# Angles in turns, a kernel stored in halves, and rotary tables on VectorE between evictions

**Trace summary.** How to read it: one execution, slowest core, us unless ns; L and a number is a source line. 1 busy time by engine, 2 the same in 40 slices (tenths; PEclk the granted TensorE clock), 3 DMA queues, 4 the chain that set the end, 5 groups by cost and what they waited for, 6 DMA issues and landing times. The chain is left out here.

```text
span 1612.0 us, 30668 instructions
## 1 busy us (share of the span) xinstructions
PE 1473.5 (91%) x8307; PEld 1216.8 (75%) x8307; DVE 1011.8 (63%) x2577; ACT 649.4 (40%) x1806; POOL 785.8 (49%) x876
## 2 busy tenths in 40 slices
PE   0779879899979999999899999989999999899998
PEld 0658757688868888888788788768888888787777
DVE  8534565277757777777653278657777777535443
ACT  1011123176645555555411266545555555322211
POOL 7922142165666666766440166666666667200300
PEclk9879979999989999999999999989999999999999
DMA  3540021410047777777521410067777777411201
GB/s 110 190 164 1 12 99 59 138 52 33 26 131 207 209 208 208 206 208 207 160 68 39 138 47 26 26 180 201 211 209 204 207 208 207 145 52 30 92 26 39
DMA packets 190472, 200.88 MB, mean 125 GB/s; under 512 B 26483, under 2 KB 150547, under 8 KB 189140
## 3 DMA queue, kind: packets, MB, share of 16 engines
q1 hardware_dynamic: 163396, 118.31, 24.0%
q0 software_dynamic: 27024, 81.95, 17.5%
HBM read 189.59 MB, written 10.57 MB: 124 GB/s over the span
## 5 line engine op out<-in xcount | busy, mean ns | idle before, releaser
L1522 POOL DMA_INDIRECT vb<-in_vrows,vidx x256 | 246.8, 964 | 116.6 <-issue 68.1
L1667 DVE CUSTOM_DVE_ANT_0 smin<-sps,mask 128x576 f32<-128x576 f32 x256 | 193.6, 756 | 153.6 <-PE sps L1546 135.0
L1574 PE MATMUL ops<-pT,vb 128*128 128x128 f32 x2048 | 270.2, 275 | 0.0
L1409 POOL TENSOR_TENSOR qc<-qc,qs 128x256 f32<-128x256 f32 x160 | 158.5, 1011 | 223.4 <-DVE qs L1389 223.2
L1619 ACT COPY pT<-tps 128x512 f32<-128x512 f32 x256 | 149.8, 585 | 284.8 <-PE tps L1556 255.6
L1574 PEld LDWEIGHTS ops<-pT,vb 128*128 128x128 f32 x2048 | 248.7, 192 | 0.0
L1517 POOL DMA_INDIRECT kq<-in_kpages,kidx x186 | 188.2, 1012 | 87.9 <-POOL vidx L1510 50.1
L1630 ACT ACTIVATE pm<-smin,low 128x544 f32<-128x544 f32 x256 | 191.8, 749 | 37.2 <-DVE low L1667 36.3
L1544 PE MATMUL sps<-kq 128*128 128x288 f32 x512 | 172.9, 420 | 9.8 <-DMA kq<-in_kpages 6.2
L1556 PE MATMUL tps<-cst,pm 128*128 128x128 f32 x1024 | 157.0, 276 | 8.7 <-DVE pm L1687 7.7
L1275 PE MATMUL pq<-wh,x3h 128*128 128x512 f32 x384 | 158.8, 414 | 4.3 <-PEq L173 4.3
(11 more groups left out here) (332 smaller groups left out, 2714.9 us busy)
## 6 DMA issues: line engine op xcount, KB each, us to landing
kq<-in_kpages SPq DMA_DIRECT2D x832, 64.0 KB
kq<-in_wqkv SPq DMA_DIRECT2D x48, 256.0 KB, 3.1
toep<-scratch_kpad SPq DMA_DIRECT2D x16, 512.0 KB, 4.7
worw<-in_wo SPq DMA_DIRECT2D x28, 256.0 KB, 2.7
rtab<-scratch_ropetab SPq DMA_DIRECT2D x2, 2048.0 KB, 10.8
scratch_vnew<-qc SPq DMA_DIRECT2D x64, 64.0 KB, 1.8
vn<-scratch_vnew SPq DMA_DIRECT2D x64, 64.0 KB, 1.9
vb<-in_vrows,vidx POOLq DMA_INDIRECT x256
```

Source lines behind the costliest of these rows:

```text
L1409: half = pool.tensor_tensor(cos_part[:, :, o], cos_part[:, :, o], sin_part[:, :, 1 - o], ALU.add)
L1522: pool.indirect_dma_start(vb[:, s, c, :], None, vrows, bass.IndirectOffsetOnAxis(vidx[:, s, c:c + 1], 0)).then_inc(v_in[s], 16)
L1574: last = pe.matmul(ops[:, s, h * P:(h + 1) * P], vb[:, s, c, h * HD:(h + 1) * HD], pT[:, us, c * P:(c + 1) * P], start=(h == 0 and c == 0) ...
L1667: dve.tensor_tensor_reduce(out=sm[:, us, :].rearrange("p (j n) -> p j n", j=2), in0=sps[:, us, :, 0:CA], in1=mask[:].rearrange("p (j n) -> ...
```

**Old kernel.**

| what | us |
|---|---|
| time, median of 3 | 1618.76 |
| the profiled execution's own time | 1613.79 |
| its span | 1612.0 |
| PE busy | 1473.5 (91%) |
| DVE busy | 1011.8 (63%) |
| ACT busy | 649.4 (40%) |
| POOL busy | 785.8 (49%) |
| convolution stage | 0 to about 95 |
| mean granted TensorE clock | 0.969 |

**Task.**

```python
def _get_kernel(log_dt, C, log_A_real, A_imag, length):      # 32 heads, 64 modes, length 512
    dt = jnp.exp(log_dt)
    Cc = C[..., 0] + 1j * C[..., 1]
    A = -jnp.exp(log_A_real) + 1j * A_imag
    dtA = A * dt[:, None]
    Ct = Cc * (jnp.exp(dtA) - 1.0) / A
    P = dtA[:, :, None] * jnp.arange(length, dtype=jnp.float32)
    K = 2.0 * jnp.einsum('hn,hnl->hl', Ct, jnp.exp(P)).real
    return K
# y = causal convolution of u (32 sequences here) with K, + u * D, masked by length

def _rope(t, pos):                                           # needs cos and sin of pos * inv_freq
    inv_freq = 1.0 / THETA ** (jnp.arange(0, D, 2, dtype=jnp.float32) / D)
    freqs = pos[..., None].astype(jnp.float32) * inv_freq
    cos = jnp.cos(freqs)[:, :, None, :]
    sin = jnp.sin(freqs)[:, :, None, :]
    t1, t2 = (t[..., :D // 2], t[..., D // 2:])
    return jnp.concatenate([t1 * cos - t2 * sin, t2 * cos + t1 * sin], axis=-1)
```

**Modification.** It does five things.

1. The angles are counted in turns. One multiplication by 1/2π on the small table replaces it on all columns; the fold is a rounding and a subtraction, and ScalarE's sine takes the scale and the phase. Three long passes with a split 2π and the final clamp go. Small angles, coarse angles and fine angles have semaphores of their own, and so have their sines.
2. The part of the coefficients that needs no sine is made by GpSimd, and the rest is reshaped into fewer, wider operations. Coefficients are multiplied into the sines, and only their sum by the magnitude.
3. The kernel's matmuls, eviction and store go in two halves of 16 heads; the first Toeplitz loads wait for the first half alone.
4. The fold of the rotary angles and the table products move from GpSimd to VectorE, one operation between two evictions of the convolution. GpSimd keeps the first product, the gathers and the store.
5. In routing, GpSimd splits one chunk of the weights after each token tile, and the loads follow in the same order.

The diff, cut to its core:

```diff
-def reduce_angles(link, dve, theta, turns, phases, spare=None):
...
-    link(dve.tensor_scalar(turns, turns, MAGIC, None, ALU.add))
-    link(dve.tensor_scalar(turns, turns, MAGIC, None, ALU.subtract))
-    for part in (TWO_PI_1, TWO_PI_2, TWO_PI_3):
-        if spare is None:
-            link(dve.scalar_tensor_tensor(out=theta, in0=turns, scalar=-part, in1=theta, op0=ALU.mult, op1=ALU.add))
...
+    def angles(self, dve, between):
+        k, NA, ang, turns = self.k, self.NA, self.ang, self.turns
+        link = Link(dve, self.tab_steps)
+        TS, STT = dve.tensor_scalar, dve.scalar_tensor_tensor
+        dve.wait_ge(self.ang_made, 2)
+        link(TS(turns[:, 0:NA], ang[:, 0:NA], k.c("halfpi"), INV_2PI, ALU.add, ALU.mult))
+        between()
+        link(TS(turns[:, NA:], ang[:, NA:], INV_2PI, None, ALU.mult))
+        between()
+        link(TS(turns[:], turns[:], MAGIC, None, ALU.add))
+        between()
+        link(TS(turns[:], turns[:], MAGIC, None, ALU.subtract))
+        between()
+        link(STT(out=ang[:], in0=turns[:], scalar=-TWO_PI_1, in1=ang[:], op0=ALU.mult, op1=ALU.add))
+        between()
+        link(STT(out=ang[:], in0=turns[:], scalar=-TWO_PI_2, in1=ang[:], op0=ALU.mult, op1=ALU.add))
+        between()
+        link(STT(out=ang[:], in0=turns[:], scalar=-TWO_PI_3, in1=ang[:], op0=ALU.mult, op1=ALU.add))
+        between()
+        link(TS(ang[:, 0:NA], ang[:, 0:NA], k.c("halfpi"), None, ALU.add))
+        between()
+        TS(ang[:], ang[:], PI_IN, -PI_IN, ALU.min, ALU.max).then_inc(self.ang_ready, 1)
+        between()
+        link(TS(self.nw[:, 0:2, :], self.nw[:, 0:2, :], -SCALE, None, ALU.mult))
+        return link
+
+    def tables(self, dve, link, between):
...
+        dve.wait_ge(self.trig3_done, 1)
+        link(dve.tensor_scalar(self.ang[:, NA:], self.turns[:, NA:], -1.0, None, ALU.mult))
...
+        for j, (lo, hi) in enumerate(((cos, cos), (sin, neg), (cos, cos), (sin, neg))):
+            for part, src in ((slice(0, HALF), lo), (slice(HALF, HD), hi)):
+                between()
+                dve.tensor_tensor(tab[:, j, :, part], src, bc(self.nw[:, j, part], 1, TILES), ALU.mult).then_inc(self.tab_ready, 1)
...
-            sp.wait_ge(kern_kept, 1)
-            sp.dma_start(kpad_dst, ksb[:].rearrange("a (h b) -> a h b", b=B_N)).then_inc(kpad_out, 16)
-            sp.wait_ge(kpad_out, 32)
+            for j in range(2):
+                heads = slice(j * NS // 2, (j + 1) * NS // 2)
+                sp.wait_ge(kern_kept, j + 1)
+                sp.dma_start(kpad_dst[:, heads, :], ksb[:].rearrange("a (h b) -> a h b", b=B_N)[:, heads, :])\
+                    .then_inc(kpad_out[j], 16)
+            sp.wait_ge(zero_out, 16)
+            sp.wait_ge(kpad_out[0], 16)
             for s in range(0, RING, 2):
                 sp.dma_start(toep[:, s:s + 2, :], dram["toeplitz"](s)).then_inc(toep_in[s // 2], 16)
+            sp.wait_ge(kpad_out[1], 16)
...
-            act.wait_ge(angle_ready, 1)
-            act.activation(trig[:], theta[:], ACT.Sin).then_inc(trig_done, 1)
+            act.wait_ge(const_in, 16)
+            act.wait_ge(half_turn, 1)
+            act.activation(htrig[:, 0, :], hturn[:, 0, :], ACT.Sin, scale=-TURN, bias=k.c("quarter"))
+            act.activation(htrig[:, 1, :], hturn[:, 1, :], ACT.Sin, scale=-TURN).then_inc(half_trig, 1)
+            for j in range(2):
+                act.wait_ge(x_turn, j + 1)
+                cols = slice(NY + j * NX, NY + (j + 1) * NX)
+                act.activation(trig[:, cols], turns[:, cols], ACT.Sin, scale=-TURN, bias=k.c("angle")[:, j:j + 1]).then_inc(x_trig, 1)
+            act.wait_ge(y_turn, 1)
+            act.activation(trig[:, 0:NY], turns[:, 0:NY], ACT.Sin, scale=-TURN, bias=k.c("angle")[:, 0:1]).then_inc(y_trig, 1)
             rotary.sines(act)

         @block.gpsimd
         def _(pool):
-            rotary.tables(pool, const_in)
+            link = Link(pool, coef_steps)
+            cri, mre, im = s4in[:, 3:5, :], dm[:, 1, :], s4in[:, 2, :]
+            pool.wait_ge(half_ready, 1)
+            link(pool.tensor_tensor(cross[:, 0], cri, bc(mre, 1, 2), ALU.mult))
...
+            pool.tensor_tensor(norm[:, 2, :], norm[:, 0, :], norm[:, 1, :], ALU.add).then_inc(dcoef_ready, 1)
+            rotary.indices(pool, const_in)
...
+            link(TT(sx.rearrange("p (h a) -> p h a", a=A_N), bc(base[:, 0, :], 2, A_N), av, ALU.mult))
             for j in range(2):
...
+                cols = turns[:, NY + j * NX:NY + (j + 1) * NX]
+                link(TS(cols, sx, k.c("phase")[:, j:j + 1], MAGIC, ALU.add, ALU.add))
+                STT(out=cols, in0=cols, scalar=MAGIC, in1=sx, op0=ALU.subtract, op1=ALU.subtract).then_inc(x_turn, 1)
+            link(TT(sy.rearrange("p (h b) -> p h b", b=B_N), bc(base[:, 0, :], 2, B_N), bv, ALU.mult))
+            link(TS(turns[:, 0:NY], sy, k.c("phase")[:, 0:1], MAGIC, ALU.add, ALU.add))
+            STT(out=turns[:, 0:NY], in0=turns[:, 0:NY], scalar=MAGIC, in1=sy, op0=ALU.subtract, op1=ALU.subtract).then_inc(y_turn, 1)
...
+            for j, ex in enumerate((ex1, ex2)):
+                dve.wait_ge(x_trig, j + 1)
+                TT_(ex[:], trigx[j], bc(coef[:, j, :], 2, A_N), ALU.mult)
+            TT_(ex1[:], ex1[:], ex2[:], ALU.add)
             dve.wait_ge(mag_done, 1)
...
+            TT_(xx[:], ex1[:], magx, ALU.mult)
+            dve.wait_ge(y_trig, 1)
+            for j in range(2):
+                cols = slice(j * NY // 2, (j + 1) * NY // 2)
+                STT(out=ey[:].rearrange("p h b -> p (h b)")[:, cols], in0=trig[:, cols], scalar=k.c("sign"),
+                    in1=mag[:, cols], op0=ALU.mult, op1=ALU.mult).then_inc(xy_ready, 1)
...
+            evict()
+            tab_link = rotary.angles(dve, evict)
+            for _ in range(4):
+                evict()
+            rotary.tables(dve, tab_link, evict)
+            for _ in range(NS - 22):
+                evict()
...
-            body(0, True)
-            split_first(pool, 0)
-            with pool.Fori(1, TILES // 2) as it:
-                body(it, False)
-            split_first(pool, 1)
+            for t in range(TILES):
+                pool.wait_ge(x2_ready, t + 1)
+                if t >= 2:
+                    pool.wait_ge(x3_ready, t - 1)
+                pool.tensor_tensor(x2b[:, t % 2], x2[:, t % 2], bb2[:], ALU.add).then_inc(x2b_ready, 1)
+                split_first(pool, t // KC, t % KC)
```

More of the change, by code:

```diff
@@ L78, in constants @@
     put("avals", (A_STEP * np.arange(A_N))[None])
-    put("phase", np.where(p < MODES, np.float32(math.pi / 2), 0)[:, None])
-    put("phase2", np.where(p < MODES, np.float32(math.pi), np.float32(math.pi / 2))[:, None])
+    phases = np.stack([np.where(p < MODES, 0.25, 0.0), np.where(p < MODES, 0.5, 0.25)], 1).astype(np.float32)
+    put("phase", phases)
+    put("angle", phases * np.float32(TURN))
+    put("quarter", np.float32(0.25) * np.float32(TURN))
     put("halfpi", np.float32(math.pi / 2))
@@ L226, in tables @@
         link(pool.tensor_scalar(k.table[:], k.table[:], 0.0, float(PAGES - 1), ALU.max, ALU.min))
[L227 to L248, removed]
+        for idx, cols, rows, offset in ((k.kpage, NB * PG, HD, "prow"), (k.vrow, NB * VC, PS, "smod")):
+            f = self.spare[:, 0:cols]
             link(pool.tensor_copy(f, idx[:]))
@@ L278, in s4_phase @@
     dta = sb("dta", [P, 2, NS])
-    sm = sb("sm", [P, 12, NS])
-    theta = sb("theta", [P, NT])
+    sm = sb("sm", [P, 4, NS])
+    cross = sb("cross", [P, 2, 2, NS])
+    norm = sb("norm", [P, 3, NS])
+    dcoef = sb("dcoef", [P, 2, NS])
+    base = sb("base", [P, 2, NS])
+    hturn = sb("hturn", [P, 2, NS])
+    htrig = sb("htrig", [P, 2, NS])
+    grow = sb("grow", [P, 2, NS])
+    prod = sb("prod", [P, 2, 2, NS])
+    coef = sb("coef", [P, 2, NS])
+    steps = sb("steps", [P, NY + NX])
     turns = sb("turns", [P, NT])
@@ L374, in _ @@
             TT(magx, bc(dta[:, 0, :], 2, A_N), av, ALU.mult).then_inc(expo_ready, 1)
[L375 to L378, removed]
-            for j in range(2):
[L380 to L386, removed]
+            link(TS(base[:, 0, :], dta[:, 1, :], INV_2PI, None, ALU.mult))
+            link(TS(base[:, 1, :], dta[:, 1, :], 0.5 * INV_2PI, None, ALU.mult))
+            link(TS(hturn[:, 0, :], base[:, 1, :], 0.25, None, ALU.add))
+            link(TS(hturn[:, 0, :], hturn[:, 0, :], MAGIC, None, ALU.add))
+            link(TS(hturn[:, 1, :], base[:, 1, :], MAGIC, None, ALU.add))
+            STT(out=hturn[:], in0=hturn[:], scalar=MAGIC, in1=bc(base[:, 1, :], 1, 2), op0=ALU.subtract,
+                op1=ALU.subtract).then_inc(half_turn, 1)
+            sy, sx = steps[:, 0:NY], steps[:, NY:]
+            link(TT(sx.rearrange("p (h a) -> p h a", a=A_N), bc(base[:, 0, :], 2, A_N), av, ALU.mult))
+            for j in range(2):
+                cols = turns[:, NY + j * NX:NY + (j + 1) * NX]
[4 more added lines that the diff above has]
```

(123 more changed lines are left out.)

75 lines of the change are left out of this document (35 added, 40 removed).

**After the run.** Run time went down by 1.6%.

The changed kernel takes 1594.57 us (median of 4 runs, 1593.71 to 1596.57) against 1619.1 us (median of 4 runs, 1616.82 to 1623.93). The ratio is 0.9838 with a 95% interval of 0.9817 to 0.9858: 24.5 us less by the medians. The profiled execution of the changed kernel has a span of 1592.3 us, that of the kernel before 1612.0 us, so these two traces differ by 19.7 us only.

A forecast was written before the change was run, and what follows sets the result against it. In the first 95 us nothing overlaps the chain making the convolution kernel. An earlier start, mostly removed hole and possible store wait net some 23 us, routing 1 us: 1595 us, range 1588 to 1603.

The forecast's parts named there:

- The operands are ready near 24.5 us, 19 less: Convolution kernel's chain on VectorE: about 17 us remain where 36 stood, so TensorE's first product operands come 19 us sooner.
- Halves take another 1 to 2 us off: Convolution kernel's store: storing it in halves takes 1 to 2 us more off the wait before the convolution.
- Under 1 us of stall from VectorE's table work: Convolution: 7 us of angle work and eight 0.69 us table products over 22 evictions stall TensorE under 1 us.
- The hole mostly goes, and the stage waits 2 to 4 us for the table's store: Convolution's end: table store starts near head 21, behind almost all Toeplitz loads; 4.25 us hole mostly goes, 2 to 4 us wait possible.
- The sum of the stage, 23 us: Convolution stage: net gain of some 23 us from earlier start, hole and store together.
- the earlier start: Convolution: TensorE starts it near 35.5 us, 20 us earlier.
- 13, 10 and 2 us could cancel the gain: Strongest counter-case: evictions at 1.6 us a head (13), table store wholly exposed (10), routing slowed (2); 1621 us.
- Routing: 1 us less, plus or minus 2: Routing: spreading GpSimd's weight splits relieves the last pair of tiles, gives part to the others; 1 us less, plus or minus 2.

**Why the prediction was right in its sum, and which steps missed.**

The prediction said 1595 us, from 23 us less in the convolution stage and 1 in routing. Measured were 1594.57 us, a ratio of 0.9838 (0.9817 to 0.9858). The mechanism was right, and that the number came within half a microsecond is luck: halving the kernel gave more than forecast, the tables' store gave nothing, routing gave 4.8 us in the traces and not 1, and a stage that the prediction left out took 4.6 us back.

**The main cause** is the shorter chain that makes the convolution kernel while TensorE stands idle, together with the move of the rotary tables that let the stage end when the chain did. TensorE's first operands are ready at 25.8 us in place of 43.7, its convolution starts at 35.0 in place of 55.9, and the stage is over at 72.7 in place of 95.4. With the large angles folded in radians again the operands were ready 10.5 us later, the stage ended 10.6 us later and the kernel took 1600.81 us. With the tables back on GpSimd the stage ended 11.0 us later, at 83.7, though TensorE was done at 63.8, and the kernel took 1603.41 us. With nothing but the tables' move the stage took 92.6 us and the kernel 1611.35. In the traced stage the move gives 2.8 to 7.1 us by itself and 11.0 once the chain is short; by the medians it gives 8.4 us (4.4 to 11.3) by itself and 8.8 once the chain is short, so that it is worth more behind a short chain is not shown by the times.

The turns account for 10.5 us of the earlier operands. With the angles in radians the product `xx` was still ready at 35.5 us where the kernel before had it at 43.7: these 8.2 us came with what that run kept, the small angles' sines of their own and the coefficients remade and in part on GpSimd. How they divide among these was not tested.

**"The operands are ready near 24.5 us, 19 less": held.** It was 25.8, 17.9 less. Most of the miss is VectorE waiting beside GpSimd. The change puts GpSimd's first product of the rotary angles earlier, at 12.3 us. Timeline of the changed kernel:

```profile
11.53 0.49 DVE L426 TENSOR_SCALAR turns<-steps,cst 128x512 f32<-128x512 f32 x1
...
12.29 2.54 POOL L202 TENSOR_TENSOR ang<-pos,cst 128x512 f32<-128x512 f32 x2
...
12.66 1.27 DVE L426 TENSOR_SCALAR turns<-steps,cst 128x512 f32<-128x512 f32 x1
13.97 1.41 DVE L427 SCALAR_TENSOR_TENSOR turns<-turns,steps 128x512 f32<-128x512 f32 x1
```

The first and the third line are the same operation, 0.49 us alone and 1.27 beside GpSimd; the fourth took 0.69 us in its other execution. That is 1.5 us on the chain. In the run with the tables on GpSimd, where this product came at 28.9 us, `xx` was ready 1.4 us earlier.

**"Halves take another 1 to 2 us off": too small.** With the kernel made and stored in one piece the convolution starts 3.1 us later (38.1 against 35.0). In the traces the parts add up to 2.9: the last product takes 1.28 us whole and 0.71 for a half, the matmuls 3.6 and 1.8, the eviction 1.21 and 0.68.

**"Under 1 us of stall from VectorE's table work": held.** The 224 matmuls behind 28 heads ran in one row, in 27.30 us, with 7 us of angle work and eight products of 0.68 us between the evictions.

**"The hole mostly goes, and the stage waits 2 to 4 us for the table's store": both halves missed, and they cancelled.** It was forecast that the store, issued late, would hold up hardly any Toeplitz load and then be waited for. The store was issued at 58.4 us and shared the DMA engines with the last Toeplitz load, issued at 58.9. That one load took 9.5 us where the median of its kind is 4.6, and a hole of 4.08 us stayed. Only two heads stood behind the hole in place of four, but one late load costs as much as two. The store landed after 9.2 us, at 67.6, before the convolution ended, so nothing was waited for. The reasoning had the store behind almost all of the loads; it needed to be behind all of them. With the store held until the last load had landed there was no hole, the store took 6.7 us, and the stage ended at 71.5 in place of 72.7: 1593.09 us, no difference. The DMA time of these transfers has to go somewhere before the stage ends. The Trainium skill (DMA: Bandwidth & Descriptors, section on queues, rings and completion order) says that each DMA engine takes turns between the queues that have work for it, packet by packet; the trace agrees in that both the load and the store, from two queues, took longer side by side (9.5 against 4.6 us, 9.2 against 6.7).

**The sum of the stage, 23 us: near the top of its own terms.** About 20 us for the earlier start, up to 4.25 for the hole and 2 to 4 back for the store make 19 to 23. Measured were 22.7: 17.9 from the operands, 3.0 on the way from them to the convolution, nothing from hole and store, and 1.8 that was not forecast, in the convolution's matmuls (33.8 us before, 32.0 after), which spent less time at half clock. Before, the first 4 us were at a granted clock of 0.50, the next 2 at 0.55, and the first 4 behind the hole at 0.63 and 0.52; after, the first 4 us were at 0.50, the next 2 at 0.96, and behind the hole the first 2 were at 0.81 and the last 0.7 at 0.50.

**"13, 10 and 2 us could cancel the gain": none of the three came.** Evictions kept up, no wait for the store was left, and routing got faster. The three make 25 us, which gives 1620 and not 1621.

**"Routing: 1 us less, plus or minus 2": too small.** The stage went from 98.1 to 93.3 us, and with the routing part alone the kernel took 0.9979 of the time before (0.9962 to 0.9997). The prediction had the cost of GpSimd's weight splits move from the last pair of tiles to the others. But the first pair had been paying as well, and more. There too GpSimd split four chunks in a row (218.3 to 226.8 us) beside VectorE's chain. Timeline of VectorE in the first pair, before:

```profile
220.91 2.79 DVE L1113 TENSOR_TENSOR y2l<-y2T,y2h 128x512 fp32r<-128x512 f32 x2
...
225.47 1.31 DVE L1125 SCALAR_TENSOR_TENSOR oh<-cst,ixf,oh 128x8 f32<-128x8 f32 x1
```

The same operations of the changed kernel, where GpSimd was done with two chunks at 205.0 us:

```profile
202.10 0.69 DVE L1151 TENSOR_TENSOR y2l<-y2T,y2h 128x512 fp32r<-128x512 f32 x1 [1.02 <-ACT y2h L1036]
203.08 0.73 DVE L1151 TENSOR_TENSOR y2l<-y2T,y2h 128x512 fp32r<-128x512 f32 x1 [0.29 <-ACT y2h L1036]
...
205.29 0.23 DVE L1163 SCALAR_TENSOR_TENSOR oh<-cst,ixf,oh 128x8 f32<-128x8 f32 x1
```

Counted from the start of the stage, the first pair's first output was there at 40.6 us before and at 37.7 after, 3.0 of the 4.8 us; the two middle pairs gave 0.5 and the last pair 1.3. In the last pair one chunk's split takes 1.9 us, and the last of them now ends at 261.4 us, 0.6 us after the gates of the last pair begin at 260.8; before, four chunks in a row (278.7 to 287.1 us) lay beside the gates that began at 282.7, and one 8-column operation of those took 1.31 us where it takes 0.23 alone. VectorE's busy time in the stage fell by 5.6 us, from 62.9 to 57.3. The stage's mean granted clock rose from 0.86 to 0.89 as well; what share of the 4.8 us that is was not separated.

**Not foreseen: the mixing stage.** Its code is the same, and it took 107.6 us in place of 103.0. The rows by stretch (columns: us, busy time of PE, PE's weight load, DVE, ACT and POOL with counts, then granted clock, DMA share and GB/s) show where. Changed kernel:

```profile
107.65:112.65 5.00, 5.00 (x33) 4.39 (x32) 2.14 (x7) 0.41 (x2) 0.31 (x1) 1.00 0.00 0
112.65:117.65 5.00, 4.39 (x16) 2.37 (x15) 0.95 (x2) 0.00 (x0) 0.10 (x1) 1.00 0.01 2
117.65:122.65 5.00, 5.00 (x22) 4.89 (x23) 3.62 (x8) 1.07 (x2) 2.44 (x2) 0.50 0.00 0
122.65:127.65 5.00, 5.00 (x28) 4.27 (x27) 1.24 (x6) 0.72 (x2) 1.28 (x2) 0.82 0.00 0
```

The same part of the stage in the kernel before:

```profile
135.37:140.37 5.00, 4.98 (x19) 2.85 (x16) 0.74 (x2) 0.41 (x2) 0.00 (x0) 1.00 0.00 0
140.37:145.37 5.00, 4.80 (x31) 4.36 (x32) 4.30 (x9) 1.07 (x2) 2.60 (x2) 1.00 0.00 0
```

TensorE's clock fell to half (1.2 GHz) at 117.65 us and stayed there for over 6 us, after a stretch in which TensorE did less (16 matmuls and 4.39 us of work); before the change it stayed at 2.4 GHz. Just before the fall TensorE waited 0.61 us for VectorE's output `x`. So it did in the run with the store held, the one other trace with a fall at this place; in the six remaining traces the same wait was 0.22 to 0.24 us. Of these six, the one with the tables' move alone had a shorter fall some 3 us later, so the longer wait goes with the fall and is not shown to be its cause. Over the eight traces (the two kernels and six variants between them) the mixing stage took 102.3 to 107.6 us, and the longer ones have the lower mean clock (0.93 down to 0.87). It is not the start of the stage that decides: with the stage beginning at 72.7 and 71.5 us it took 107.6 and 107.3, but at 75.6 it took 103.6. What decides it stays open. So 4.6 of the 27.5 us that the two changed stages gained were given back in the trace, by a stage that no line of the change touches and whose clock was lower. It also hides steps: with the kernel in one piece the convolution stage was 3 us longer and the mixing stage 4 us shorter, and the times do not tell the two kernels apart.

**The median gained more than the traces show** (24.5 against 19.7 us). The old convolution stage is itself uncertain: in two traces of the same code it took 95.4 and 99.7 us, and in the longer one a single VectorE operation of the chain lost 2 us beside GpSimd. Timeline of the run with the routing part alone:

```profile
44.16 2.37 POOL L141 TENSOR_TENSOR ang<-ang,tab 128x1024 f32<-128x1024 f32 x1
44.37 2.71 DVE L426 TENSOR_TENSOR xx<-ex 128x512 f32<-128x512 f32 x1
```

In the profile of the kernel before, the same operation took 0.69 us. That profile's execution took 1613.79 us, below the four (1616.82 to 1623.93) that the median is taken from. Behind the first projection, too, the eight traces scatter over 7 us (1194.5 to 1201.5) with the same work. The two traces without the routing part have the two shortest of these (1194.5 and 1195.7); whether that part costs something there, which would fit the 3.2 us that it gave by the median beside 4.5 in its stage, was not tested. That this scatter makes up the difference is likely and not shown.

**What to carry to other kernels.**

Where one engine stands idle behind a chain on another, shorten the chain first; then look at once for what ends the stage next, since here another engine's side work (the tables) would have taken 11 us of the stage's 22.7. Side work went between evictions at no cost here: an eviction of 0.38 us and a product of 0.68 kept to TensorE's 0.89 us a head, and the three passes of 1.2 us were covered by the four banks. GpSimd work beside VectorE did least harm in small pieces, one after each tile; in runs of four it fell on VectorE's chains of small operations, in the first pair of tiles as well as in the last. So look for every place where the two meet, not for one row.

**What the runs showed of the hardware.**

- A VectorE operation that starts while GpSimd runs one of its own can wait for about the rest of it. GpSimd's first 512-column product ran from 12.29 to about 13.56 us (half of 2.54), and the VectorE operation that started at 12.66 and takes 0.49 us alone ended at 13.93; `xx`, 0.69 us alone, started at 44.37 and ended at 47.08, 0.55 us after GpSimd's operation did. The Trainium skill (SBUF — State Buffer, section on who interferes with whom) calls the port pair of the two engines an exclusive lock, held for the whole instruction by whoever comes first; these two cases agree.
- Operations of 8 columns that take 0.23 us alone took up to 1.31 us beside GpSimd's split of a 512-column chunk. With four chunks in a row beside them the routing stage took 98.1 and 98.5 us, with one after each tile 93.3 to 95.3.
- TensorE's clock can fall to 1.2 GHz in the middle of a stage that keeps TensorE busy 92% of the time (99.0 of 107.6 us), for over 6 us, and whether it does so changed between kernels with the same code in that stage: 102.3 to 107.6 us. The two traces with the fall at that place had a wait of 0.61 us of TensorE just before it, the other six one of 0.22 to 0.24.
- A 2 MB store beside a 0.5 MB load made the load take 9.5 us in place of 4.6, and was itself 2.5 us longer (9.2 against 6.7).
